# Output stores issued from ScalarE's queue instead of the sync queue

## The diff under test

`out_store` goes from the sync engine's program to ScalarE's, with the same wait for GpSimd's finished rows and the same four issues. It stands at the end of the same slot as before.

```diff
         @block.sync
-            def out_store(g, o):
-                n = 12 * g + o
-                sp.wait_ge(fin_ok, upto(fin_ok, g, (10 * o + 9) // 4))
-                for s in range(4):
-                    dst = bands(out_rows[NB * g + o // 3], s, 2 * (o % 3), 2 * (o % 3) + 2)
-                    sp.dma_start(dst, res[C * s:C * s + C, 10 * H * (n % 4):10 * H * (n % 4) + dst.shape[1] * BW
-                                          ].rearrange("p (q r) -> p q r", r=BW)).then_inc(out_w[n % 4], 16)
...
-                for g, n in at(s, BACK + 1, U):
-                    for o in range(12):
-                        if (10 * o + 9) // 4 == n:
-                            out_store(g, o)
...
         @block.scalar
+            def out_store(g, o):
+                n = 12 * g + o
+                act.wait_ge(fin_ok, upto(fin_ok, g, (10 * o + 9) // 4))
+                for s in range(4):
+                    dst = bands(out_rows[NB * g + o // 3], s, 2 * (o % 3), 2 * (o % 3) + 2)
+                    act.dma_start(dst, res[C * s:C * s + C, 10 * H * (n % 4):10 * H * (n % 4) + dst.shape[1] * BW
+                                          ].rearrange("p (q r) -> p q r", r=BW)).then_inc(out_w[n % 4], 16)
...
                 for g, n in at(s, GELU):
                     importance(g)
+                for g, n in at(s, BACK + 1, U):
+                    for o in range(12):
+                        if (10 * o + 9) // 4 == n:
+                            out_store(g, o)
```

## What the kernel has to compute

```python
xn = _gn(x)                                    # 32 groups of one channel
y = conv(xn, conv_w, dilation=5) ...           # one output channel, batch norm
imp = sigmoid(gelu(y)); xs = xn * imp
idx = sort(top_k(imp.reshape(B, -1), 192))
tokens = take(xs, idx) + pos[idx]
t1 = layernorm(tokens + attention(tokens))     # 8 heads of 4 channels
t2 = layernorm(t1 + feed_forward(t1))
xf = xs with t2 put at idx
return x + xf
```

## Where the time went without the edit

| What | Before |
|---|---|
| Median of 3 runs | 1498.41 us (1491.35 to 1502.11) |
| Profiled execution, its time | 1501.31 us |
| Profiled execution, span | 1499.5 us |
| TensorE matmul busy | 1126.9 us (75%) |
| VectorE busy | 1014.9 us (68%) |
| GpSimd busy | 705.7 us (47%) |
| ScalarE busy | 681.9 us (45%) |
| DMA | 247.11 MB, mean 165 GB/s |

### Its profile

How to read it: one execution, slowest core, us unless ns; L and a number is a source line. 1 busy time by engine, 2 the same in 40 slices (tenths; PEclk the granted TensorE clock), 3 DMA queues, 4 the chain that set the end, 5 groups by cost and what they waited for, 6 DMA issues and landing times. The chain is left out here.

```text
span 1499.5 us, 25189 instructions
## 1 busy us (share of the span) xinstructions
PE 1126.9 (75%) x7976; PEld 796.8 (53%) x7976; DVE 1014.9 (68%) x2969; ACT 681.9 (45%) x1538; POOL 705.7 (47%) x957
## 2 busy tenths in 40 slices
PE   1685755678676897788877897789768878878757
PEld 0453433456455665566555664566445556556524
DVE  7256786777567778777877778777767766454533
ACT  0343322254434464556444563555345444546524
POOL 0222217424624366437553664457446654754253
PEclk8797879788889899989997999799968687879855
DMA  8698756544345678567965787555534535535649
GB/s 186 181 287 202 204 147 175 146 108 128 99 125 139 168 208 225 139 183 208 233 160 154 206 229 204 144 166 158 134 91 119 138 77 147 133 97 168 171 139 268
DMA packets 181239, 247.11 MB, mean 165 GB/s; under 512 B 70741, under 2 KB 77141, under 8 KB 181109
## 3 DMA queue, kind: packets, MB, share of 16 engines
q1 hardware_dynamic: 170613, 238.47, 59.3%
q10 hardware_dynamic: 2304, 4.65, 1.5%
q0 software_dynamic: 8192, 2.40, 1.1%
HBM read 123.62 MB, written 121.80 MB: 164 GB/s over the span
## 5 line engine op out<-in xcount | busy, mean ns | idle before, releaser
L1001 POOL TENSOR_SCALAR res<-res,mom 128x440 f32<-128x440 f32 (+1 forms) x256 | 156.2, 611 | 405.3 <-DVE res L1288 403.8
L860 ACT ACTIVATE pr<-sc,least 96x192 f32<-96x192 f32 x512 | 185.6, 413 | 352.8 <-DVE least L1243 325.6
L533 PE MATMUL cv<-X,w_conv 128*77 128x330 f32 (+1 forms) x1024 | 316.3, 436 | 18.1 <-ACT cvr L820 16.2
L651 PE MATMUL sc<-k_t,qm 128*96 128x192 f32 x1024 | 247.6, 370 | 18.2 <-issue 6.6
L1243 DVE TENSOR_REDUCE least<-sc 96x2 f32<-96x384 f32 x256 | 139.8, 549 | 154.6 <-PE sc L651 125.3
L834 ACT ACTIVATE wgt<-ib,eps_col,mom 128x440 f32<-128x440 f32 (+1 forms) x256 | 175.2, 691 | 115.7 <-PE ib L580 97.8
L812 ACT COPY xt<-xb 110x512 f32<-110x512 f32 x225 | 132.1, 587 | 182.2 <-PE xb L517 125.2
L533 PEld LDWEIGHTS cv<-X,w_conv 128*77 128x77 f32 x1024 | 157.8, 164 | 88.2 <-ACT cvr L820 30.2
L517 PE MATMUL xb<-cst,X 128*110 128x128 f32 x900 | 157.7, 304 | 56.2 <-ACT xt L812 34.9
L651 PEld LDWEIGHTS sc<-k_t,qm 128*96 128x96 f32 x1024 | 171.1, 187 | 39.8 <-issue 26.9
L664 PE MATMUL pp<-cst,pr 96*96 96x96 f32 x1024 | 144.7, 268 | 55.1 <-ACT pt L871 45.8
(11 more groups left out here) (173 smaller groups left out, 1547.5 us busy)
## 6 DMA issues: line engine op xcount, KB each, us to landing
table<-xt SPq DMA_DIRECT2D x240, 224.0 KB
rt<-table SPq DMA_DIRECT2D x240, 224.0 KB
out<-res SPq DMA_DIRECT2D x320, 137.5 KB
X<-in_x SPq DMA_DIRECT2D x58, 412.5 KB, 5.9
X<-in_x SPq DMA_DIRECT2D x58, 343.8 KB, 4.3
conv_rows<-cvr SPq DMA_DIRECT2D x64, 188.0 KB
y<-conv_rows SPq DMA_DIRECT2D x64, 165.4 KB
out<-res SPq DMA_DIRECT2D x64, 68.8 KB
```

The costliest lines, as they stand in the source:

```text
L533: last = mm(cv[0:KS * OUT_T, 0:CUT[half]], w_conv[:, 4 * q + z].rearrange("p k t -> p (k t)"), X[:, m % XI, at0:at0 + CUT[half]], start=z ...
L651: last = mm(sc[0:HALF, k % 2, K * h:K * h + K], qm[:, 2 * pair + h, HALF * half:HALF * half + HALF], k_t[:], start=True, stop=True)
L860: last = A(pr[:, unit % 2, 2 * pair + h, :], sc[0:HALF, k % 2, K * h:K * h + K], ACT.Exp, scale=-1.0, bias=least[:, k % 2, h:h + 1])
L1001: last = gp.tensor_scalar(v, v, 1.0, mom[:, NB * g + b, 0:1], ALU.mult, ALU.add)
```

## Expected

No engine is full; the engine last in each slot of about 4.1 us sets the time. From 1498 us, plus 49 for issues on ScalarE, minus 12 for the freed sync queue: 1535 us, range 1490 to 1590.

## Measured

The kernel now needs 2.2% more time.

The changed kernel takes 1531.99 us (median of 10 runs, 1521.99 to 1537.24) against 1499.21 us (median of 10 runs, 1491.35 to 1506.13) for the kernel before: a ratio of 1.0217, with a 95% interval of 1.0188 to 1.0247. It is slower by 33 us. All ratios and intervals leave out the runs in a slower state, one of 2375 us of the kernel before and one of 1514 us of the last experiment's kernel. The profiled execution has a span of 1530.6 us, 31.1 us more than the one of before.

A forecast was written before the change was run, and what follows sets the result against it.

The forecast's parts named there:

- 384 issues of 0.514 us, 197 us, 2.06 us in each store's slot: Store issues moved to ScalarE, at the slot's end: 384 x 0.514 = 197 us, 2.06 us in each of 96 slots.
- A quarter of that comes through, 49 us: ScalarE's slots with a store: waits hide part of the 197 us of issues; a quarter, 49 us, lengthens the kernel.
- The freed sync queue wins back 12 us: Sync queue, without waits for GpSimd's rows: loads come sooner; 12 of TensorE's 13.8 us wait for reloaded rows won.
- The cost reaches TensorE through the copy of the turned probabilities: Next slot's ScalarE copies, behind the issues: they feed TensorE, which already waits 49.8 us for the turned probabilities.
- The rival: ScalarE hides its issues, the freed sync queue brings the reloaded rows in time, 1467 us: ScalarE's waits hide all issues; TensorE's waits before transposes halve, 31 us: 1467 us; chance of over 1% faster 0.17.

The follow-up runs named there:

- the last experiment's kernel: Against the kernel before: all four issues on ScalarE in one slot, apart, behind first exponentials, weights, second turn and at the end; 1503.35 us, ratio 1.0018.

## Afterwards

### Why the prediction came out

The prediction said 1535 us; 1532 us was measured. The main cause of the slowdown is that four DMA issues in a row hold up ScalarE's instruction stream for 1.99 us at each of the 96 stores, so that results of ScalarE come late and the slot behind a store takes 4.51 us in place of 4.04. Small stores in the same place, with the real ones left on the sync queue, took 1525 us against 1497, and the real ones issued two at a time in two slots took 1497 us. What surrounds the issues was ruled out as a cause of its own: with ScalarE's added wait for GpSimd alone the kernel took 1498 us, and the stores' bytes on the second queue cost nothing in the kernel with two issues at a time. The direction and the time that the issues take were foreseen for the right reason; that the total came so near is in part luck, as the points show.

Point by point:

- *384 issues of 0.514 us, 197 us, 2.06 us in each store's slot.* It held: 191.2 us, 1.99 us. The single issue has a median of 0.448 us.
- *A quarter of that comes through, 49 us.* No row had given the quarter. In the slot behind a store it came near: 0.47 of 1.99 us. Over the whole run the term was too large, as the kernel lost 33 us, 0.17 of 191.2 us; other slots made up a part. The prediction took one share for all stores, but only 9.6 of the 31.1 us were lost by 1132 us, with half of the stores done, and the rest came where slots are short. Nor does the cost grow in proportion: with half of the issues on ScalarE the loss was 0.1% within an interval from -0.2 to +0.5%, not half. The first issues go on beside the operation ahead of them: in one stretch followed operation by operation, two issues were over 0.36 us before the next copy began, which waited for TensorE, while four held up a copy whose input was there by 1.16 us.
- *The freed sync queue wins back 12 us.* This step failed; no gain showed. The kernel with all stores on ScalarE's queue, two at a time, has the sync queue just as free and takes 1.0017 (0.9990 to 1.0044) of the old time. And with small stores on ScalarE and the sync queue as loaded as before, the ratio was 1.0162 (1.0094 to 1.0230), no worse than the 1.0217 of the changed kernel; a gain of 12 us, 0.8%, would have put it near 1.030. The queue used its freedom to wait longer elsewhere: for TensorE to free a buffer of reloaded rows, 157.7 us in place of 59.9, and for ScalarE's copy, 581.4 us in place of 489.6. TensorE's waits ahead of the transposes of reloaded rows fell by 5.6 us in sum (48.3 to 44.9 and 13.8 to 11.6). The two errors, a cost over the whole run taken 16 us too high and a gain of 12 that did not come, nearly cancel in the sum.
- *The cost reaches TensorE through the copy of the turned probabilities.* Only in part. TensorE's wait for it did rise, from 49.8 to 65.2 us, but with the four issues moved behind that copy the wait fell to 44.6 us and the kernel still took 1523 us. What the slow kernels share is VectorE's wait for ScalarE's weights: 21.6 us in the changed kernel, 20.1 with the small stores and 20.2 with the four issues moved, against 3.4 before the change.
- *The rival: ScalarE hides its issues, the freed sync queue brings the reloaded rows in time, 1467 us.* It needed ScalarE to hide its issues and TensorE's waits for reloaded rows to halve. Two at a time the issues cost nothing that can be measured, but the kernel then took 1497 us and not 1467: the waits did not halve in any run (in the kernel with two at a time they were 44.8 and 12.4 us, against 48.3 and 13.8).

The Trainium skill says, in "DMA: Bandwidth & Descriptors", section "Issuing engines are not separate DMA queues", that starting DMAs from several engines saves only the time that the sequencer takes to start them. The runs agree: the saving was some 199 us on the sync queue (from the first to the last issue of each store before the change), and with the issues two at a time on ScalarE it bought nothing, 1497 us as before.

What stays open is how the loss travels from ScalarE to the end, slot by slot. VectorE's wait for the weights goes with it in every kernel measured, but no run delayed the weights alone, and how much of a late slot is made up later was only read from single traces. A run with three issues was not made, so the length from which a stop begins to cost lies somewhere between two issues and four.

### What to carry to other kernels

A DMA issue is no free instruction on an engine that computes: look in the order of time whether the engine has an operation running beside it, and whether its next operation already has its inputs. One or two issues among computing operations cost nothing that could be measured here (intervals up to +0.5%), four in a row cost 2.2%; so split a store's issues over the slot or over two slots before giving up the placement. Before moving work off a queue, ask what that queue waits for: the one here waited for the computing engines itself and gave nothing back.

### What the runs showed of the hardware

- The slow kernels have slower matmuls. With equal counts, TensorE's matmul busy time rose by 24.8 us (1126.9 to 1151.7) in the changed kernel, whose span grew by 31.1 us, and by 11.4 us (to 1138.3) with the small stores alone, whose span grew by 19.7. With two issues at a time it rose by 7.2 us (to 1134.1) and the kernel lost nothing, so busy time alone does not make the loss. From 1100 to 1400 us the mean granted clock was 0.81 before, 0.74 in the changed kernel, 0.76 with the small stores and 0.80 with two issues at a time; a lower mean is more time at the lower of its two levels (1.2 and 2.4 GHz). Worked out from the means over the whole span (0.843 and 0.828), the kernel before spends 470 us there and the changed one 527. So the low clock goes with the stop; whether it adds time of its own, or only fills what would have been idle, no run separates.
- An issue takes as long for 4 KB as for 69 to 138 KB: medians of 0.443 and 0.448 us. With the four put apart among other operations the median is 0.338 us.
